# x and the adjacency diagonal loaded in ten groups of eight tiles along the stream, instead of whole ahead of it, in a sparse two-layer graph kernel

## The chip, the core and the metric

The kernel runs on one core of one Trainium2 chip, as one launch. The metric is the device time in microseconds (us) from start to end of an execution; three executions of the kernel before are given, and one more that the hardware profiler recorded. Engines: TensorE (PE; PEld is its weight load), VectorE (DVE), ScalarE (ACT), GpSimd (POOL), SyncE (SP, which here only issues DMAs). ACTq and SPq are the instruction queues of ScalarE and SyncE, from which they issue DMAs.

## What is computed

`adj` is a 10000 x 10000 float32 matrix, dense in memory, with about 0.02% of its entries and the whole diagonal nonzero. Two graph layers run on `x` (10000 x 128), with one normalisation behind each:

```
h  = item_feat @ W_item.T + b_item
x1 = layernorm(x + relu(adj @ h + (x @ W_user.T + b_user)))
d  = rowsum(adj) ** -0.5
x2 = layernorm(x1 + relu((d[:,None] * adj * d[None,:]) @ x1 @ W))
```

The output is `x2`. `adj` is 400 MB; everything else is small (`x` is 5.12 MB, the diagonal 40 KB).

## The kernel before

**Tiles.** The 10000 rows are cut into 79 tiles of 128 (the last has 16: `NFULL` is 78, `NT` 79, `REST` 16). The first stage reads all of `adj` once, tile by tile, and finds the nonzeros of each row; the second stage uses what was found and doesn't read `adj` again.

**The stream.** A tile of `adj` is 128 x 10000, in one of two buffers `adj_rows[0]`, `adj_rows[1]`. It is loaded in four pieces of 128 x 2500 (1250 KB each, `load` in SyncE's program, the DMA at L310). ScalarE takes the sign of each piece as bf16 (`sign`, L662). SyncE may load piece p of tile t once the sign of piece p of tile t - 2 is written (the wait at L309 on `s_sign[p]`), so at most eight pieces are under way. TensorE folds the signs with powers of two (`fold`, L496), VectorE reads columns out of the folded sums (`find`, L811 to L862; `entries`, L894), GpSimd gathers the values and the rows of `item` (L418, L422), VectorE builds a small scatter matrix (`scatter`, L864), TensorE multiplies (L531, L534), and VectorE adds `x`, normalises and writes `y` (`residual` L927, `norm` L939, the write of `y` at L949). Each engine has one program of 79 + 7 iterations, written out straight; a tile passes the steps at different iterations: sign in iteration t, find in t + 1, entries and gathers in t + 2, scatter in t + 4, products in t + 5, normalisation in t + 6, store in t + 7.

**SyncE's program (L305 to L327).** Tile 0 of `adj`; three weight matrices; the two biases, behind `s_const`; tile 1; then the whole of `x` but its last 16 rows in one DMA (L321, 128 partitions x 78 rows of 512 B), these 16 rows in another (L323); then a hardware loop (`Fori`) over pairs of tiles from tile 2 on, and the last tile.

**ScalarE's program (L653 to L716).** The diagonal of `adj`, 9984 elements of 4 B that lie 40004 B apart, in one DMA (L667); a wait for GpSimd's memsets (L669); the last 16 elements in another DMA (L670); then `sign` of tile 0, two copies of the transposed weights (L674) and the iterations. In iteration i ScalarE issues two small DMAs of its own besides: the tile's own rows of `item` (L708, 64 KB, for tile i - 2, which TensorE needs in iteration i + 3), and the store of `y` (L712, 64 KB, for tile i - 7). `y` has two buffers: VectorE waits at L948, before it writes `y` of a tile, for the store of the tile two before it. From iteration 5 on, ScalarE copies a tile of `x` (L687); the wait for `x`, for all of it, stands once, at L684.

**VectorE's program.** It waits for the whole diagonal (L792) before anything else: its constants (L793 to L809, among them the powers of two that `fold` needs), then the iterations. The diagonal is read in `find` (L859), in `scatter` (L872) and, in the second stage, by ScalarE (L727).

**TensorE** transposes two weight matrices (L486), waits for ScalarE's copies of them (L487), and then folds.

Of the kernel before, what the change touches and what calls it, by code (L numbers as in the profile page):

```python
# [27 lines left out]
def gnn_kernel(nc, x, adj, item, W_item, b_item, W_user, b_user, W1, out):  # L28
# [22 lines left out]
    OWN = (CH - 1) * P  # L51
    GROUPS = -(-NT // GROUP)
    RING2 = 2 * GROUP
    NF = 2 + SLOTS
# [6 lines left out]
    with ExitStack() as ctx:  # L61
# [6 lines left out]
        def sem(name):  # L68
            return ctx.enter_context(nc.semaphore(name))
# [90 lines left out]
        s_w = sem("weights_landed")  # L160
        s_x = sem("x_landed")
        s_wT = sem("weights_transposed")
# [16 lines left out]
        s_own = [sem(f"own_rows_landed{b}") for b in range(RING)]  # L179
        s_diag = sem("diagonal_landed")  # L180
        s_val = sem("values_masked")
# [87 lines left out]
        def stage(k, b, lag):  # L269
# [4 lines left out]
            return RING * kk + pp, kk, pp, 2 * kk + pp // 2, pp % 2  # L274

        def rows(t):

            return bass.ds(t * P, height(t))
# [4 lines left out]
        def live(t):  # L283
            return not isinstance(t, int) or 0 <= t < NT
# [20 lines left out]
        def _(sp):  # L305
            def load(k, b, r0, n=P):
                for p in range(PIECES):

                    sp.wait_ge(s_sign[p], 2 * k + b - 1 if not isinstance(k, int) or k else 0)  # L309
                    sp.dma_start(adj_rows[b][0:n, p * PW:(p + 1) * PW],  # L310
                                 adj[bass.ds(r0, n), p * PW:(p + 1) * PW]).then_inc(s_adj[b][p], 16)
# [8 lines left out]
            load(0, 1, P)  # L320
            sp.dma_start(xall[:, 0:NFULL, :],  # L321
                         x[0:NFULL * P, :].rearrange("(b p) d -> p b d", p=P)).then_inc(s_x, 16)
            sp.dma_start(xall[0:REST, NFULL, :], x[NFULL * P:N, :]).then_inc(s_x, 16)  # L323
            with sp.Fori(1, PAIRS) as k:
                for b in range(2):
                    load(k, b, k * (2 * P) + b * P)
            load(PAIRS, 0, NFULL * P, REST)  # L327
# [325 lines left out]
        def _(act):  # L653
# [12 lines left out]
            diag_view = adj_flat[0:(NFULL * P - 1) * (N + 1) + 1:N + 1, :].rearrange("(t p) o -> p (t o)", p=P)  # L666
            act.dma_start(diag[:, 0:NFULL], diag_view, allow_slow_non_contiguous=True).then_inc(s_diag, 16)  # L667
            tail_view = adj_flat[NFULL * P * (N + 1):(N - 1) * (N + 1) + 1:N + 1, :]
            act.wait_ge(s_zero, NZERO)  # L669
            act.dma_start(diag[0:REST, NFULL:NT], tail_view, allow_slow_non_contiguous=True).then_inc(s_diag, 16)  # L670
            sign(0, 0, 0, range(PIECES))
# [4 lines left out]
            def body(k, b):  # L676
# [5 lines left out]
                if live(t):  # L682
                    if isinstance(t, int) and t == 0:
                        act.wait_ge(s_x, 32)  # L684
                    act.wait_ge(s_wTc, 2)
                    act.wait_ge(s_xt, t)
                    nc.scalar.copy(xs[:, :], xall[:, t, :]).then_inc(s_xs, 1)  # L687
# [22 lines left out]
                if live(t):  # L710
                    act.wait_ge(s_y[p2], c2 + 1)
                    act.dma_start(y_dram[rows(t), :], y[p2][0:height(t), :]).then_inc(s_yst[p2], 16)  # L712

            iterations(act, body, LAG)
# [65 lines left out]
        def _(dve):  # L780
# [10 lines left out]
            dve.wait_ge(s_const, NCONST)  # L791
            dve.wait_ge(s_diag, 32)  # L792
            nc.vector.memset(bad[:, :], 0.0)  # L793
# [17 lines left out]
            def find(t, kk, pp, c2, p2):  # L811
# [13 lines left out]
                for lv in range(2):  # L825
# [31 lines left out]

                dve.wait_ge(s_codes, t + 1)
                link(nc.vector.scalar_tensor_tensor(out=listed[:, :], in0=diag[:, bass.ds(t, 1)], scalar=0.0,  # L859
                                                    in1=rowcodes[p2][:, 0:1], op0=ALU.is_gt, op1=ALU.add))  # L860
# [276 lines left out]
```

## Time and profile before

| | |
|---|---|
| three executions | 1435.04, 1437.76, 1438.18 us; median 1437.76 us |
| the profiled execution | 1435.29 us; its span, first to last instruction, 1433.6 us |
| busy, share of the span | PE 75%, DVE 76%, ACT 60%, POOL 47% |
| DMA | 454.65 MB moved, 317 GB/s on the mean |
| mean granted TensorE clock | 0.796 of full speed |

Busy time is a mean over the whole span. Here the span has parts with different limits: the stretch before ScalarE's first sign, the stream of `adj` up to about 1120 us, and the second stage from about 1184 us on. In the slices, the DMA line says how busy the core's 16 DMA engines were on the mean, and the GB/s line what they moved. Packets are the pieces in which the DMA engines move data; the time that they took is given by queue: q1 holds SyncE's DMAs, q10 ScalarE's, q0 GpSimd's, q8 and q14 bring instructions.

### The profile page before, as it was taken

The page shows a single profiled execution, that of the slowest core. Times are in us where ns is not written, and L with a number is a line of the kernel's source. Part 1 is how long each engine was busy: PE and PEld are TensorE (multiplying, and loading weights), DVE is VectorE, ACT ScalarE, POOL GpSimd, SP SyncE. Part 2 cuts the span into 40 slices and gives each one's busy share as a digit, 9 for nine tenths or more (in the row PEclk, how much of TensorE's full clock was granted, in tenths as well). Part 3 has the DMA queues.
Part 4 walks back from the last instruction along what each step waited for, and adds up shares of the span by engine and source line. Part 5 has one row for each costly group of instructions (what it writes and reads, how often), then busy time and mean ns, then how long its engine had stood idle before and what let it go on. Part 6 is the DMA issues. An engine that isn't in the chain of part 4 may idle for free.

```text
span 1433.6 us, 22319 instructions
## 1 busy us (share of the span) xinstructions
PE 1068.5 (75%) x5297; PEld 699.3 (49%) x5297; DVE 1085.2 (76%) x5980; ACT 865.6 (60%) x1268; POOL 670.7 (47%) x914
## 2 busy tenths in 40 slices
PE   0278888877888888778887878888787865676664
PEld 0135545454554554444554545545454555566554
DVE  0188888888888887888888788888886665777775
ACT  0597776777767676777777777777776511222221
POOL 0044444534444444444434353443434337888784
PEclk9987887897878787887888788788887565766776
DMA  9999999999999999999999999999997113333342
GB/s 349 265 409 407 408 409 409 408 411 410 410 404 404 398 387 399 370 399 379 382 395 400 366 406 402 398 399 392 395 394 252 25 25 82 95 94 94 97 97 61
DMA packets 124115, 454.65 MB, mean 317 GB/s; under 512 B 34450, under 2 KB 74852, under 8 KB 83988
## 3 DMA queue, kind: packets, MB, share of 16 engines
q1 hardware_dynamic: 59300, 410.46, 71.3%
q0 software_dynamic: 20864, 27.36, 7.7%
q10 hardware_dynamic: 43824, 15.42, 4.3%
q8 instruction: 45, 0.74, 0.2%
q14 instruction: 82, 0.67, 0.1%
HBM read 442.92 MB, written 10.24 MB: 316 GB/s over the span
## 4 chain that ended last, share of the span: by engine, by line
DMA 57%; POOL 11%; issue 11%; PE 9%; ACT 4%; ACTq 4%; DVE 3%; POOLq 0%; SPq 0%; DVEq 0%
DMA adj_rows<-in_adj_dram 57%; POOL G L449 8%; ACT signs L662 4%; ACTq L670 3%; PE bank L496 3%; PE bank L570 2%; PE bank L531 1%; PE bank L534 1%; POOL Gs L445 1%; POOL vix L443 1%; PE bank L520 1%; DMA G<-y_scratch,jix 1%; POOL vraw L418 0%; POOL G L422 0%; DMA G<-in_L_gnn_item_feat_dram,jix 0%
## 5 line engine op out<-in xcount | busy, mean ns | idle before, releaser
L662 ACT ACTIVATE signs<-adj_rows 128x2500 bf16<-128x2500 f32 (+1 forms) x316 | 720.7, 2281 | 133.2 <-DMA adj_rows<-in_adj_dram 128.8
L496 PE MATMUL bank<-signs,pow 128*128 128x500 bf16 (+1 forms) x1580 | 470.5, 437 | 244.0 <-ACT signs L662 200.0
L496 PEld LDWEIGHTS bank<-signs,pow 128*128 128x128 bf16 (+1 forms) x1580 | 145.2, 107 | 482.6 <-ACT signs L662 215.8
L412 POOL TENSOR_TENSOR vix<-rel,tile_base 128x3 uint32<-128x3 uint32 x79 | 15.0, 190 | 534.0 <-DVE rel L923 518.2
L418 POOL DMA_INDIRECT vraw<-in_adj_dram,vix x237 | 224.9, 949 | 74.0 <-issue 73.9
L422 POOL DMA_INDIRECT G<-in_L_gnn_item_feat_dram,jix x237 | 223.9, 945 | 72.2 <-issue 72.2
L570 PE MATMUL bank<-M,G 128*128 128x128 f32 x474 | 120.8, 382 | 84.1 <-DMA G<-y_scratch,jix 40.8
L449 POOL DMA_INDIRECT G<-y_scratch,jix x158 | 152.0, 962 | 40.0 <-issue 31.0
L570 PEld LDWEIGHTS bank<-M,G 128*128 128x128 f32 x474 | 96.9, 274 | 99.5 <-issue 57.4
L531 PE MATMUL bank<-M,G 128*128 128x128 f32 x632 | 117.9, 349 | 1.6 <-DMA G<-in_L_gnn_item_feat_dram,jix 1.6
L531 PEld LDWEIGHTS bank<-M,G 128*128 128x128 f32 x632 | 113.6, 268 | 1.8 <-issue 1.8
L695 ACT COPY aggT<-bank 128x128 f32<-128x128 f32 x79 | 21.0, 266 | 149.0 <-PE bank L534 148.7
L534 PE MATMUL bank<-M,ones_col 128*1 128x128 f32 x632 | 107.8, 328 | 0.0
L520 PEld LDWEIGHTS bank<-fields,steps_m 128*128 128x128 f32 x474 | 91.8, 261 | 22.9 <-issue 10.1
L743 ACT ACTIVATE sq<-mv 128x1 f32<-128x1 f32 x79 | 16.0, 203 | 137.2 <-DVE mv L1043 135.2
L520 PE MATMUL bank<-fields,steps_m 128*128 128x18 f32 x474 | 80.9, 303 | 4.1 <-DVE steps_m L886 4.1
L1009 DVE TENSOR_SCALAR M<-iota_e,rall,vall 128x128 f32<-128x128 f32 x237 | 81.7, 347 | 2.0 <-PE bank L570 2.0
L931 DVE SCALAR_TENSOR_TENSOR res<-bank,feat 128x128 f32<-128x128 f32 x79 | 22.7, 288 | 74.7 <-PE bank L545 74.7
L1017 DVE TENSOR_SCALAR zs<-bank,dinv 128x128 f32<-128x128 f32 x79 | 27.6, 349 | 63.9 <-PE bank L578 63.4
L534 PEld LDWEIGHTS bank<-M,ones_col 128*1 128x1 f32 x632 | 55.2, 97 | 38.9 <-issue 9.0
L874 DVE TENSOR_SCALAR M<-iota_e,rall,vall 128x128 f32<-128x128 f32 x237 | 67.5, 342 | 0.0
L817 DVE TENSOR_REDUCE lowest<-bank 128x1 f32<-128x500 f32 x79 | 53.6, 678 | 15.7 <-PE bank L496 12.5
(144 smaller groups left out, 1931.8 us busy)
## 6 DMA issues: line engine op xcount, KB each, us to landing
adj_rows<-in_adj_dram SPq DMA_DIRECT2D x312, 1250.0 KB, 24.8
G<-in_L_gnn_item_feat_dram ACTq DMA_DIRECT2D x78, 64.0 KB, 7.6
y_scratch<-y ACTq DMA_DIRECT2D x78, 64.0 KB
G<-y_scratch SPq DMA_DIRECT2D x78, 64.0 KB
out_dram<-y ACTq DMA_DIRECT2D x78, 64.0 KB
vraw<-in_adj_dram,vix POOLq DMA_INDIRECT x237, 5.8
G<-in_L_gnn_item_feat_dram,jix POOLq DMA_INDIRECT x237, 6.1
G<-y_scratch,jix POOLq DMA_INDIRECT x158, 2.6
```

What stands on the lines that cost most here:

```text
L418: pool.indirect_dma_start(vraw[pp][:, q:q + 1], None, adj_flat, bass.IndirectOffsetOnAxis(ap=vix[pp][:, q:q + 1], axis=0)).then_inc(s_vg[p ...
L422: pool.indirect_dma_start(G[pp][:, q, :], None, item, bass.IndirectOffsetOnAxis(ap=jix[pp][:, q:q + 1], axis=0)).then_inc(s_G[pp], 16)
L449: pool.indirect_dma_start(G[pp][:, q, :], None, y_dram, bass.IndirectOffsetOnAxis(ap=jix[pp][:, q:q + 1], axis=0)).then_inc(s2_G[pp], 16)
L496: last = nc.tensor.matmul(psM[pp][:, 0:CW], pow2[0:n, blk, :], signs[p][0:n, j * CW:(j + 1) * CW], start=(blk == 0), stop=(blk == NB - 1))
L520: last = nc.tensor.matmul(psF4[:, q, :], steps_m[:, q * P:(q + 1) * P], fields[p2_2][:, :], start=True, stop=True)
L531: nc.tensor.matmul(psA[:, 0:P], G[pp][:, q, :], M[p2][:, q, :], start=(q == 0), stop=(q == CH))
L534: last = nc.tensor.matmul(psA[0:1, P:2 * P], ones_col[:, :], M[p2][:, q, :], start=(q == 0), stop=(q == CH))
L570: last = nc.tensor.matmul(psA2[p2][:, 0:P], rows[q], M[p2][:, q, :], start=(q == 0), stop=(q == CH))
L662: nc.scalar.activation(signs[p][0:n, :], adj_rows[b][0:n, p * PW:(p + 1) * PW], ACT.Sign, accum_out=sgn[b][0:n, p:p + 1]).then_inc(s_sign[ ...
L817: nc.vector.tensor_reduce(lowest[:, :], m, AX_X, ALU.min)
L874: last = nc.vector.tensor_scalar(M[p2][:, q, :], iota_e[:, 0:P], rall[:, bass.ds(t * CH + q, 1)], vall[:, bass.ds(t * CH + q, 1)], ALU.is_ ...
L1009: ins = nc.vector.tensor_scalar(M[p2][:, q, :], iota_e[:, 0:P], rall[:, bass.ds(t * CH + q, 1)], vall[:, bass.ds(t * CH + q, 1)], ALU.is_e ...
```

## The change

`x` is loaded in ten groups of eight tiles (the tenth has six, and the 16 rows of the last tile by themselves), and so is the diagonal. Group 0 of each is loaded where the whole was: of `x` behind tile 1 on SyncE, of the diagonal first on ScalarE. Group g from 1 to 9 follows tile 8g - 6: SyncE issues it behind that tile's four loads, ScalarE at the end of that iteration, behind its own-row load and its `y` store. The last 16 rows of `x` go behind tile 77, the last 16 elements of the diagonal at the end of iteration 70. Groups alternate between two semaphores. The waits are at the first use of a group: ScalarE's in iteration 8g + 5, VectorE's in `find` of tile 8g; VectorE's wait ahead of its constants is gone. SyncE's loop over pairs of tiles is written out straight, with constants in its waits and addresses.

```diff
@@ SyncE
             load(0, 1, P)
-            sp.dma_start(xall[:, 0:NFULL, :],
-                         x[0:NFULL * P, :].rearrange("(b p) d -> p b d", p=P)).then_inc(s_x, 16)
-            sp.dma_start(xall[0:REST, NFULL, :], x[NFULL * P:N, :]).then_inc(s_x, 16)
-            with sp.Fori(1, PAIRS) as k:
-                for b in range(2):
-                    load(k, b, k * (2 * P) + b * P)
+
+            def load_x(g):
+                t0, t1 = g * XT, min((g + 1) * XT, NFULL)
+                sp.dma_start(xall[:, t0:t1, :],
+                             x[t0 * P:t1 * P, :].rearrange("(b p) d -> p b d", p=P)).then_inc(s_x[g % 2], 16)
+
+            load_x(0)
+            for t in range(2, NFULL):
+                load(t // 2, t % 2, t * P)
+                if t % XT == 2 and t // XT + 1 < XG:
+                    load_x(t // XT + 1)
+            sp.dma_start(xall[0:REST, NFULL, :], x[NFULL * P:N, :]).then_inc(s_x[(XG - 1) % 2], 16)
             load(PAIRS, 0, NFULL * P, REST)
@@ ScalarE
-            act.dma_start(diag[:, 0:NFULL], diag_view, allow_slow_non_contiguous=True).then_inc(s_diag, 16)
-            tail_view = adj_flat[NFULL * P * (N + 1):(N - 1) * (N + 1) + 1:N + 1, :]
+
+            def load_diag(g):
+                t0, t1 = g * XT, min((g + 1) * XT, NFULL)
+                act.dma_start(diag[:, t0:t1], diag_view[:, t0:t1],
+                              allow_slow_non_contiguous=True).then_inc(s_diag[g % 2], 16)
...
+            load_diag(0)
             act.wait_ge(s_zero, NZERO)
-            act.dma_start(diag[0:REST, NFULL:NT], tail_view, allow_slow_non_contiguous=True).then_inc(s_diag, 16)
             sign(0, 0, 0, range(PIECES))
...
-                    if isinstance(t, int) and t == 0:
-                        act.wait_ge(s_x, 32)
+                    if t % XT == 0:
+                        act.wait_ge(s_x[t // XT % 2], landed(t // XT))
...
                     act.dma_start(y_dram[rows(t), :], y[p2][0:height(t), :]).then_inc(s_yst[p2], 16)
+                if live(t0) and t0 % XT == 2 and t0 // XT + 1 < XG:
+                    load_diag(t0 // XT + 1)
+                if t0 == NFULL - 8:
+                    load_diag_tail()
@@ VectorE
-            dve.wait_ge(s_diag, 32)
...
                 dve.wait_ge(s_codes, t + 1)
+                if t % XT == 0:
+                    dve.wait_ge(s_diag[t // XT % 2], landed(t // XT))
```

## Rows read from the trace of the kernel before

**Rows 1.** The page of the whole execution: busy time, the span in 40 slices, and queues.

```profile
span 1433.6 us, 22319 instructions
...
PE 1068.5 (75%) x5297; PEld 699.3 (49%) x5297; DVE 1085.2 (76%) x5980; ACT 865.6 (60%) x1268; POOL 670.7 (47%) x914
...
PEclk9987887897878787887888788788887565766776
DMA  9999999999999999999999999999997113333342
GB/s 349 265 409 407 408 409 409 408 411 410 410 404 404 398 387 399 370 399 379 382 395 400 366 406 402 398 399 392 395 394 252 25 25 82 95 94 94 97 97 61
```

**Rows 2.** The page: shares of the chain that ended last, by engine.

```profile
DMA 57%; POOL 11%; issue 11%; PE 9%; ACT 4%; ACTq 4%; DVE 3%; POOLq 0%; SPq 0%; DVEq 0%
```

**Rows 3.** SyncE's queue, first 160 us (start, duration, instruction, count); 6.73: tile 1's fourth piece.

```profile
6.73 1.88 SPq L310 DMA_DIRECT2D adj_rows<-in_adj_dram  x1
...
8.83 2.43 SPq L321 DMA_DIRECT2D feat<-in_x_dram  x1
11.29 32.85 SPq L323 DMA_DIRECT2D feat<-in_x_dram  x1
53.91 104.96 SPq L310 DMA_DIRECT2D adj_rows<-in_adj_dram  x37
```

**Rows 4.** ScalarE and its queue, timeline of the first 130 us.

```profile
0.94 0.46 ACTq L667 DMA_DIRECT2D diag<-in_adj_dram  x1
2.74 47.20 ACTq L670 DMA_DIRECT2D diag<-in_adj_dram  x1
50.05 1.28 ACT L662 ACT_TABLE_LOAD   x1 [50.05 <-issue]
51.35 2.29 ACT L662 ACTIVATE signs<-adj_rows 128x2500 bf16<-128x2500 f32 x1
...
60.59 0.26 ACT L674 COPY WuT<-bank 128x128 f32<-128x128 f32 x1
```

**Rows 5.** Who waited for whom, first 110 us (total us, times, longest).

```profile
DVE bad L793 <- DMA diag<-in_adj_dram: 51.9, 1, 51.9
...
PE bank L496 <- ACT WuT L674: 43.3, 1, 43.3
```

**Rows 6.** Busy time by stretch: PE, PEld, DVE, ACT, POOL, clock, DMA share, GB/s.

```profile
2.00:47.00 45.00, 0.69 (x2) 0.29 (x2) 0.00 (x0) 0.00 (x0) 1.74 (x13) 1.00 1.04 344
47.00:55.00 8.00, 0.00 (x0) 0.00 (x0) 3.11 (x28) 4.93 (x4) 0.00 (x0) 1.00 0.69 15
```

**Rows 7.** DMA queues, 10 to 26 us: packets, MB, share of 16 engines.

```profile
DMA packets 2284, 6.46 MB, mean 404 GB/s; under 512 B 1272, under 2 KB 1658, under 8 KB 1658
...
q1 hardware_dynamic: 1142, 6.46, 99.2%
q10 hardware_dynamic: 1142, 0.00, 4.0%
```

**Rows 8.** DMA queues, 30 to 45 us (x and the diagonal).

```profile
DMA packets 3938, 4.04 MB, mean 269 GB/s; under 512 B 1969, under 2 KB 1969, under 8 KB 3938
...
q1 hardware_dynamic: 1969, 4.03, 98.8%
q10 hardware_dynamic: 1969, 0.01, 10.6%
```

**Rows 9.** DMA queues, 47.5 to 55 us (the diagonal alone, then nothing).

```profile
DMA  9999999994299950000000000000000000000009
...
q10 hardware_dynamic: 4989, 0.02, 58.6%
```

**Rows 10.** Waits of the whole execution, and those of SyncE's queue.

```profile
ACT signs L662 <- DMA adj_rows<-in_adj_dram: 128.8, 156, 5.0
...
SPq L310 <- ACT signs L662: 896.2, 306, 9.4
```

**Rows 11.** DMA issues with time to landing: one of 6.7 us, one of 53.9 us.

```profile
adj_rows<-in_adj_dram SPq DMA_DIRECT2D x1, 1250.0 KB, 22.6
...
adj_rows<-in_adj_dram SPq DMA_DIRECT2D x1, 1250.0 KB, 5.4
```

**Rows 12.** DMA queues and issues, 120 to 320 us (the stream).

```profile
DMA packets 15456, 81.68 MB, mean 408 GB/s; under 512 B 3569, under 2 KB 7047, under 8 KB 7767
...
q1 hardware_dynamic: 8632, 76.71, 93.7%
...
q8 instruction: 7, 0.11, 0.2%
q14 instruction: 11, 0.09, 0.1%
...
adj_rows<-in_adj_dram SPq DMA_DIRECT2D x58, 1250.0 KB, 24.9
G<-in_L_gnn_item_feat_dram ACTq DMA_DIRECT2D x15, 64.0 KB, 7.5
```

**Rows 13.** The tile adj_rows from 60 to 1060 us.

```profile
L310 SPq DMA_DIRECT2D adj_rows<-in_adj_dram x293: 332/333/333, 60.7 to 1059.2; - x147
...
DMA to landing us min/median/max: 7.9/24.8/27.3
```

**Rows 14.** DMA queues, 690 to 700 us, in 40 slices.

```profile
DMA  4997966276136266799798999799989997989979
...
adj_rows<-in_adj_dram SPq DMA_DIRECT2D x3, 1250.0 KB, 25.4
```

**Rows 15.** The page: the queues that bring instructions.

```profile
q8 instruction: 45, 0.74, 0.2%
q14 instruction: 82, 0.67, 0.1%
```

**Rows 16.** ScalarE's timeline, 431 to 448 us, then VectorE's, 461 to 462 us.

```profile
434.33 2.27 ACT L662 ACTIVATE signs<-adj_rows 128x2500 bf16<-128x2500 f32 x1
...
443.45 0.45 ACTq L712 DMA_DIRECT2D y_scratch<-y  x1
...
445.56 2.27 ACT L662 ACTIVATE signs<-adj_rows 128x2500 bf16<-128x2500 f32 x1
...
461.35 0.33 DVE L949 TENSOR_SCALAR y<-feat,rs 128x128 f32<-128x128 f32 x1
```

**Rows 17.** The tile adj_rows, whole execution: the loads, first and last start.

```profile
L310 SPq DMA_DIRECT2D adj_rows<-in_adj_dram x316: 311/333/1884, 0.9 to 1105.7; - x158
```

More of the change, by code:

```diff
@@ L52, in gnn_kernel @@
     GROUPS = -(-NT // GROUP)
+    XT = 8
+    XG = -(-NT // XT)
     RING2 = 2 * GROUP
@@ L160, in gnn_kernel @@
         s_w = sem("weights_landed")
-        s_x = sem("x_landed")
+        s_x = [sem(f"x_landed{g}") for g in range(2)]
         s_wT = sem("weights_transposed")
@@ L179, in gnn_kernel @@
         s_own = [sem(f"own_rows_landed{b}") for b in range(RING)]
-        s_diag = sem("diagonal_landed")
+        s_diag = [sem(f"diagonal_landed{g}") for g in range(2)]
         s_val = sem("values_masked")
@@ L274, in stage, with landed @@
             return RING * kk + pp, kk, pp, 2 * kk + pp // 2, pp % 2
+        def landed(g):
+            return 16 * (g // 2 + 1) + (16 if g == XG - 1 else 0)
         def rows(t):
@@ L666, in _, with load_diag_tail @@
             diag_view = adj_flat[0:(NFULL * P - 1) * (N + 1) + 1:N + 1, :].rearrange("(t p) o -> p (t o)", p=P)
-            act.dma_start(diag[:, 0:NFULL], diag_view, allow_slow_non_contiguous=True).then_inc(s_diag, 16)
-            tail_view = adj_flat[NFULL * P * (N + 1):(N - 1) * (N + 1) + 1:N + 1, :]
+            def load_diag(g):
+                t0, t1 = g * XT, min((g + 1) * XT, NFULL)
+                act.dma_start(diag[:, t0:t1], diag_view[:, t0:t1],
+                              allow_slow_non_contiguous=True).then_inc(s_diag[g % 2], 16)
+            def load_diag_tail():
+                tail_view = adj_flat[NFULL * P * (N + 1):(N - 1) * (N + 1) + 1:N + 1, :]
+                act.dma_start(diag[0:REST, NFULL:NT], tail_view,
+                              allow_slow_non_contiguous=True).then_inc(s_diag[(XG - 1) % 2], 16)
+            load_diag(0)
             act.wait_ge(s_zero, NZERO)
-            act.dma_start(diag[0:REST, NFULL:NT], tail_view, allow_slow_non_contiguous=True).then_inc(s_diag, 16)
             sign(0, 0, 0, range(PIECES))
```

## The prediction

> **What bounds the kernel now.** I read the page first [rows 1, 2]: no engine is busy for more than 76% of the span, while the DMA line stands at 9 in 30 of the 40 slices, and the chain that ended last is 57% DMA. But GB/s isn't even: about 408 in most slices, 265 in the second. So I read the start by itself. SyncE issues the fourth piece of tile 1 at 6.73 us, then x at 8.83 us, and is held for 32.85 us on the DMA behind it; its next load, tile 2's first, goes out at 53.91 us [rows 3]. ScalarE is held on its second diagonal DMA for 47.20 us, loads its table at 50.05 us and takes the first sign at 51.35 us [rows 4]. VectorE waits 51.9 us for the diagonal, and TensorE 43.3 us for the weights that ScalarE copies behind its four signs [rows 5]. Nearly nothing is computed in this time, but up to 47 us the DMA engines are full; only from 47 to 55 us do they move next to nothing, 15 GB/s [rows 6]. That hole is what can be won. The waits of 50 us are not.
>
> Then I read the packets. From 10 to 26 us (tiles 0 and 1) the diagonal's queue q10 gets one packet for each of q1's, 1142 each, and the mean is 404 GB/s [rows 7]. From 30 to 45 us, with x, it is again one to one, but x's packets hold 2 KB and the mean is 269 GB/s [rows 8]. What is left of the diagonal, some 5000 packets, then runs alone [rows 9].
>
> The stream is limited by DMA, although ScalarE waits for pieces only 128.8 us in all. SyncE waits 896.2 us for signs, that is, each load goes out when a buffer comes free [rows 10], and lands 24.8 us later, while a piece takes 3.1 us of transfer (1.28 MB at 408 GB/s) [rows 11, 12, 13]: seven to eight pieces are always queued. 293 loads from 60.7 to 1059.2 us make 13.68 us a tile [rows 13]. Where the mean DMA share falls to 2 or 3 tenths for a moment, landings still take 25.4 us [rows 14]. I read this so: some of the 16 engines have run dry there while at least one is late, and a piece lands with its last engine. The late engine is never idle, so extra bytes aren't free in those dips either.
>
> **The parts of the change, and their sum.**
>
> 1. The hole. ScalarE's first sign no longer waits behind a held DMA, but for tile 0's first piece. From there each sign follows its piece, SyncE loads tile 2 behind group 0 of x, and the engines go on without a gap. Before, tile 2's first piece landed at 53.91 + 5.4 = 59.3 us; tile 1's last at 6.73 + 22.6 = 29.3 us [rows 3, 11]. After, tile 2's first lands at 29.3, plus group 0 of x (0.524 MB at 269 GB/s, 1.9 us), plus 3.1 us: 34.3 us. **Gain 25.0 us.** VectorE's constants and the weight copies now lie under tiles 0 and 1. They end at about 20 us (tile 0's last piece lands some four pieces before 29.3 us, and its sign takes 2.3 us), and what follows takes ScalarE 9.1 us a tile at least (four signs of 2.28 us) against 12.5 us of transfer.
>
> 2. x comes back. Groups 1 to 9 hold 4.59 MB. They go at x's own rate of 269 GB/s, 17.1 us, or at the stream's 408 GB/s, 11.2 us, if it was the diagonal's packets between that slowed x [rows 8, 12]. In rows 8, q1 fills 98.8% of the time by itself, so I take x's own rate: **cost 17.1 us**, and 1.9 us a group. ScalarE needs group g in iteration 8g + 5, some eleven iterations after SyncE issues it: its new wait finds it landed. The pieces of `adj` that are 1.28 MB each and keep 408 GB/s with seven or eight queued say that a load's own start and end cost nothing here [rows 11, 12, 13]. The Trainium skill (DMA: Bandwidth & Descriptors, Anatomy of one DMA) speaks against cutting x up: it gives, for DMAs on GpSimd's path, a fixed 2.0 us each beside the bytes at 436 GB/s, so an estimate by that page is 3.2 us for each group, 28.8 us in place of 17.1, and the sum would be a loss of 6.0 us. No run here shows such a price for queued loads.
>
> 3. The diagonal comes back. Groups 1 to 9 hold 8960 packets. Alone, 4989 took 58.6% of 16 engines for 7.5 us, 14 ns each on an engine, so 7.9 us for 8960 over 16 engines at most [rows 9]. Between large packets 1142 lowered 408 to 404 GB/s over 16 us, 0.16 us, so 1.2 us for 8960 [rows 7, 12]. In the stream they lie between large packets: **cost 1.2 us**. VectorE needs group g seven iterations (96 us) after its issue. Group 0 has 1024 packets and is through at about 20 us by the rate of rows 7, before the first `find`.
>
> 4. Straight code. The instruction queues brought 18 packets in 200 us beside the stream [rows 12]. SyncE's loop needed none; 304 loads written out, one or two instructions of some 64 B each (the two queues brought 1.41 MB for 22319 instructions [rows 1, 15]), are 19 to 39 KB, two to five fetches. q14's 11 packets took 0.1% of 16 engines for 200 us, 0.3 us each: 0.6 to 1.5 us if they all fall on the late engine. **Cost 1.0 us.** The 304 register moves that go cost SyncE nothing, as it waits 896 us anyway.
>
> 5. Issue time. Nine more DMAs on ScalarE at 0.46 us [rows 4] lie in front of signs that mostly wait for data; nine on SyncE, at up to 2.4 us each [rows 3], lie before loads with 24.8 us in hand. A group of x put behind eight pieces may hold SyncE until the queue has room; then the queue is full, and nothing starves. Nothing is moved on GpSimd. **No cost.**
>
> Sum: 25.0 - 17.1 - 1.2 - 1.0 = 5.7 us. The profiled execution (1435.29 us, span 1433.6 us) would become 1429.6 us; the median shown stands 2.5 us higher, so 1437.8 - 5.7 = 1432.1 us. All later stages only move forward. Bounds: with x at 408 GB/s, the diagonal at nothing and 0.6 us of code the gain is 13.2 us (1424.6 us); with x at 269 GB/s and a sixth dearer on the late engine (20 us), the diagonal at 7.9 and code at 1.5 us it is -4.4 us (1442.2 us).
>
> **New waits on q10.** A diagonal group puts 64 packets on each engine, and q10 gets one for each q1 packet, 0.37 us (8632 packets on 16 engines in 200 us [rows 12]). So it drains in 24 us, and the own rows and the `y` store of the next iteration (13.7 us later, 8 packets each) wait for the rest: (64 - 37 + 16) x 0.37 + 2 = 18 us in place of the 7.5 us of an own-row load [rows 12]. VectorE writes that `y` buffer again 17.9 us after the store's issue (443.45 to 461.35 us [rows 16]), so its wait is 0 to a few us, nine times. Behind it are VectorE's next `find`, TensorE, ScalarE's signs. But signs that are late by up to some 20 us only use up the queue, and ScalarE catches up: it can do a tile in 11.2 us (434.33 to 445.56 us [rows 16]) against 13.7 us, 2.5 us a tile, 20 us in the eight tiles to the next group. Cost 0.
>
> **The rivals.**
>
> A, given back in full: x on the late engine and the diagonal at their upper prices, or the hole less of a hole than it looks. 1436 to 1442 us. For it: the upper prices are rows too. Against: rows 7.
>
> B, hidden: x costs nothing once the mean rate has fallen under 408 GB/s, from about 460 us on [rows 1]. Tiles from about 32 on get five groups there, 5 x 1.9 = 9.5 us less: 1422.6 us. Against it: landings of 25 us in the dips [rows 14].
>
> C, slower: ScalarE is held again. L670 was held until its predecessor was nearly through [rows 4]. If the next own-row DMA (L708) is held in the same way behind a diagonal group, and if the group drains at the pace of an own-row load (up to 0.8 us a packet, 51 us) rather than at 0.37 us, ScalarE stands still for up to 37 us, nine times. It decides from about 20 us on, where queue and catch-up are used up; at 22 us each group costs 2 us, 18 us in all: 1450 us. Against it: 64 packets an engine are a tenth of the 624 that held L670, and the hold ended before all had landed.
>
> D, slower: each further transfer costs a fixed time. Tile 2's first piece took 5.4 us into idle engines against 3.1 us of transfer, so 2.3 us; nine x groups at that price are 20.7 us: 1452.8 us. That is the mechanism of the Trainium skill's fixed cost, named in part 2. Against D: the pieces are queued eight deep and keep 408 GB/s, where such a price on each 3.1 us piece would leave 235.
>
> E, no effect: something else than L670 holds the first sign to 50 us. I see nothing that could.
>
> **How the numbers follow.** Forecast as summed 0.58; A 0.17, of which about 0.05 ends slower; E 0.02; B 0.11; C 0.08; D 0.04. Likeliest, so predicted: 1432 us. A measurement of this kernel can tell some 0.2% (2.9 us) from no change: 1434.9 and 1440.6 us. The forecast's own range is 1427 to 1436 us; of its chance 0.04 ends within 0.2%. Faster: 0.54 + 0.11 = 0.65. Slower: 0.05 + 0.08 + 0.04 = 0.17. Same: 0.04 + 0.12 + 0.02 = 0.18. The range of 1424 to 1442 us takes in the bounds, A and half of B's spread, and leaves out C, D and the rest of B.
>
> **What would show it.** In the changed profile: ScalarE's first sign between 6 and 8 us; no slice of DMA under 9 before about 1100 us; tile 2's first piece landing near 34 us; the second slice near 400 GB/s in place of 265; adj_rows landing still at about 24.8 us. If ACTq shows DMAs of over 10 us behind a diagonal group, it is C. If the store's wait at L949 shows more than 10 us each time and landings fall well under 20 us, the cover of the queue is gone. If the last adj load goes out less than 3 us earlier than 1105.7 us [rows 17], the hole was paid back.

## The result and the profile after

The changed kernel took 1422.88 us in the median (four executions, 1422.01 to 1426.02) against 1436.93 us (1435.04 to 1438.18): ratio 0.9907, 95% interval 0.9888 to 0.9927, that is 13.4 us less (10.5 to 16.1). Timed again beside other kernels (below) the ratio was 0.9919. The forecast was 5.7 us less. The direction holds, and so does the hole as its cause; the size does not. The profiled execution took 1422.77 us, its span is 1421.1 us.

The page after, whole execution; these lines answer to [rows 1].

```profile
span 1421.1 us, 21614 instructions
...
PE 1052.7 (74%) x5297; PEld 692.3 (49%) x5297; DVE 1078.7 (76%) x5980; ACT 860.4 (61%) x1268; POOL 671.4 (47%) x914
...
DMA  9999999999999999999999999999998113333332
GB/s 379 401 408 407 370 408 407 364 407 409 360 403 399 394 395 408 378 388 410 390 364 409 402 359 406 372 404 403 410 406 302 25 29 83 98 95 95 93 97 60
```

The first 30 slices of the DMA line stand at 9, as before; the difference is in the GB/s. The first two slices rise from 349 and 265 to 379 and 401: the hole and the slow stretch of x are gone. From the fifth slice on, every third slice or so stands at 359 to 394, where before slices 3 to 14 stood at 398 to 411: these are the groups of x. So the trade is the one forecast, a large gain ahead of the stream against many small losses in it.

ScalarE's timeline after, from the start; it answers to [rows 4].

```profile
0.94 0.46 ACTq L682 DMA_DIRECT2D diag<-in_adj_dram  x1
6.44 1.28 ACT L674 ACT_TABLE_LOAD   x1 [6.44 <-DMA adj_rows<-in_adj_dram]
7.74 2.29 ACT L674 ACTIVATE signs<-adj_rows 128x2500 bf16<-128x2500 f32 x1
...
34.19 2.29 ACT L674 ACTIVATE signs<-adj_rows 128x2500 bf16<-128x2500 f32 x1 [3.01 <-DMA adj_rows<-in_adj_dram]
```

No diagonal DMA of tens of us is left on ACTq. The first sign waits for data alone and starts at 7.74 us instead of 51.35; tile 2's first sign starts at 34.19 us, as its piece lands. The forecast had that landing at 34.3 us.

SyncE's queue after; it answers to [rows 3].

```profile
8.46 2.57 SPq L330 DMA_DIRECT2D feat<-in_x_dram  x1
11.08 15.59 SPq L316 DMA_DIRECT2D adj_rows<-in_adj_dram  x4
26.71 0.43 SPq L330 DMA_DIRECT2D feat<-in_x_dram  x1
```

The stretches of [rows 6] after the change (the columns are as there): 401 GB/s from 2 to 47 us, and 403 from 47 to 55 us, where before it was 15.

```profile
2.00:47.00 45.00, 21.61 (x74) 9.24 (x75) 17.85 (x111) 29.93 (x27) 3.04 (x16) 0.85 1.02 401
47.00:55.00 8.00, 6.00 (x19) 3.13 (x18) 4.90 (x23) 5.09 (x5) 4.92 (x6) 0.50 1.03 403
```

Who waited for whom after, whole execution (total us, times, longest); these answer to [rows 10] and to the signs of trouble that the prediction named.

```profile
DVE y L975 <- DMA y_scratch<-y: 87.8, 8, 13.7
ACT signs L674 <- DMA adj_rows<-in_adj_dram: 76.0, 81, 5.0
...
SPq L316 <- ACT signs L674: 889.9, 260, 17.6
```

VectorE does wait for the `y` store, eight times and up to 13.7 us, where the prediction said 0 to a few us. All loads of `adj` after, by their line; these answer to [rows 13, 17].

```profile
L316 SPq DMA_DIRECT2D adj_rows<-in_adj_dram x316: 310/328/18210, 0.9 to 1090.6; - x158
...
DMA to landing us min/median/max: 8.1/22.2/31.6
```

Landings take 22.2 us in the median (before 24.8), so the queue of pieces was used up only in part. The last load goes out at 1090.6 us in place of 1105.7.

One line of the page must not be misread: the chain that ended last is now 8% DMA [rows 2], and all its shares add up to about a third. It was followed back only to about 940 us, that is through the second stage and the end of the stream; that says nothing about what limits the rest of the stream, which is still the DMA.

**Where the time went.** I took the start of the first sign of tile 8 and of tile 76, the last sign, and the start of the second stage (SyncE's first own-row load there) from the timelines of all runs. Times in us, of one profiled execution each:

| kernel | tile 8 | tile 76 | between | last sign | second stage |
|---|---|---|---|---|---|
| before | 144.0 | 1089.4 | 945.4 | 1136.6 | 1183.3 |
| after | 118.5 | 1079.2 | 960.7 | 1126.7 | 1170.5 |
| after, again (e12) | 118.6 | 1078.0 | 959.4 | 1126.6 | 1169.2 |
| e1 diagonal in groups only | 132.5 | 1081.7 | 949.2 | 1128.2 | 1171.9 |
| e2 x in groups only | 127.0 | 1082.8 | 955.8 | 1131.0 | 1176.0 |
| e3 straight code only | 142.6 | 1093.3 | 950.7 | 1139.2 | 1183.2 |
| e4 diagonal's tail moved | 150.8 | 1097.0 | 946.2 | 1143.7 | 1189.1 |
| e14 no diagonal in the stream | 115.8 | 1068.7 | 952.9 | 1118.0 | 1165.0 |
| e15 no x in the stream | 116.9 | 1062.8 | 945.9 | 1111.4 | 1156.5 |

At tile 8 the changed kernel is 25.5 us ahead, with group 1 of x and of the diagonal already paid; at tile 76 it is 10.2 us ahead (11.4 in e12). Against e3, whose loads are those of the kernel before, it is 24.1 us at tile 8 and 14.1 us (15.3) at tile 76, so one profile of the kernel before is good to some 4 us there. The 2.6 us more at the second stage are no effect: between last sign and second stage kernels that are the same there differ by 42.6 to 47.0 us. Kernels without x in the stream take 945 to 951 us between the two signs, so a few us of this column are scatter as well. The three with neither x nor groups of the diagonal in it (before, e3, e4) take 947.4 us on the mean.

### The profile page after: what moved, and what is told of

It reads as the page before. It is cut to its first block and busy times, and to the rows that moved or that the text cites. A ratio compares the mean times of both kernels' runs of the same rounds, so it can differ in the third digit from the quotient of the medians.

```text
span 1421.1 us, 21614 instructions
## 1 busy us (share of the span) xinstructions
PE 1052.7 (74%) x5297; PEld 692.3 (49%) x5297; DVE 1078.7 (76%) x5980; ACT 860.4 (61%) x1268; POOL 671.4 (47%) x914
## 5 line engine op out<-in xcount | busy, mean ns | idle before, releaser
L508 PE MATMUL bank<-signs,pow 128*128 128x500 bf16 (+1 forms) x1580 | 454.7, 425 | 189.8 <-ACT signs L674 188.6
L975 DVE TENSOR_SCALAR y<-feat,rs 128x128 f32<-128x128 f32 x79 | 24.7, 313 | 90.3 <-DMA y_scratch<-y 87.8
L1035 DVE TENSOR_SCALAR M<-iota_e,rall,vall 128x128 f32<-128x128 f32 x237 | 81.2, 345 | 2.1 <-PE bank L582 2.1
L714 ACT COPY xT<-bank 128x128 f32<-128x128 f32 x79 | 20.0, 253 | 98.0 <-PE bank L537 97.5
## 6 DMA issues: line engine op xcount, KB each, us to landing
adj_rows<-in_adj_dram SPq DMA_DIRECT2D x312, 1250.0 KB, 22.2
```

The costliest lines, as they stand in the source:

```text
L508: last = nc.tensor.matmul(psM[pp][:, 0:CW], pow2[0:n, blk, :], signs[p][0:n, j * CW:(j + 1) * CW], start=(blk == 0), stop=(blk == NB - 1))
L1035: ins = nc.vector.tensor_scalar(M[p2][:, q, :], iota_e[:, 0:P], rall[:, bass.ds(t * CH + q, 1)], vall[:, bass.ds(t * CH + q, 1)], ALU.is_e ...
```

## The experiments

Each kernel ran beside the kernel before, whose median was between 1433.9 and 1436.9 us. Ratios are against it, with their 95% intervals; 0.0010 is 1.4 us.

**Parts by themselves: e1, e2, e3.** e1 makes only the diagonal's edits; x stays whole and SyncE's loop stays.

```diff
+            load_diag(0)
             act.wait_ge(s_zero, NZERO)
-            act.dma_start(diag[0:REST, NFULL:NT], tail_view, allow_slow_non_contiguous=True).then_inc(s_diag, 16)
...
+                if live(t0) and t0 % XT == 2 and t0 // XT + 1 < XG:
+                    load_diag(t0 // XT + 1)
```

> The diagonal in ten groups, as changed; x whole behind tile 1 and SyncE's loop, as before. Theory H (all of the gain is that ScalarE is no longer held, so that the DMA engines have no hole; bytes cost the same wherever they stand): as the changed kernel, 1421 to 1426 us, ratio 0.988 to 0.993; ScalarE's first sign near 7.7 us; no slice of low DMA; tile 2's first piece later than 34 us by about the time of groups 1 to 9 of x (17 us), so near 51 us, with no gap. Rival S (the gain is that x lies in the stream, partly hidden there): most of the gain gone, 1430 to 1436 us.

1423.94 us, ratio 0.9927 (0.9906 to 0.9947). Nearly all of the gain comes with the diagonal's part alone, which is the one that frees ScalarE. Its DMA view of 2 to 102 us, in 2.5 us slices:

```profile
GB/s 320 400 440 412 420 340 424 408 440 416 340 289 291 297 293 289 295 373 436 420 420 428 432 420 404 415 347 385 402 412 408 384 385 406 416 410 399 396 405 410
```

There is no hole. And x, with no diagonal beside it, moves at 289 to 297 GB/s, not at the 269 of [rows 8]: part of x's slowness there came from the diagonal's packets. This was the first sign against step 2's price.

e2 makes only x's edits; the diagonal stays whole ahead of the first sign, with its last 16 elements behind it.

> x in ten groups and SyncE's code straight, as changed; the diagonal whole, its second DMA ahead of the first sign and VectorE's wait ahead of its constants, as before. Theory H: ScalarE stays held until the diagonal is nearly through; that is earlier than 50 us, since x no longer stands between its packets (tiles 0 and 1 and group 0 end near 31 us, then some 7000 packets alone at the rate of rows 9, about 5 us): first sign at 36 to 40 us, a hole of some 8 to 12 us in place of 8 us, and x paid in the stream: 1434 to 1441 us, no gain. Rival S: 1421 to 1427 us.

1428.37 us, 0.9952 (0.9933 to 0.9971): a gain of 6.9 us, where theory H had said none. ScalarE's timeline, and below it the DMA view of 0 to 100 us in 2.5 us slices:

```profile
2.74 30.87 ACTq L683 DMA_DIRECT2D diag<-in_adj_dram  x1
33.72 1.28 ACT L674 ACT_TABLE_LOAD   x1 [33.72 <-issue]
35.02 2.29 ACT L674 ACTIVATE signs<-adj_rows 128x2500 bf16<-128x2500 f32 x1
```

```profile
GB/s 56 352 408 440 400 399 369 416 412 400 424 271 48 4 0 160 432 408 416 412 368 410 420 419 418 425 420 424 418 399 351 431 416 391 395 398 416 396 406 401
```

The hold lasts 30.87 us in place of 47.20. Behind tile 1 and group 0 of x there is nothing left on q1, so the diagonal's packets go alone from then on and are done 16 us earlier. Nearly all of this theory H had foreseen: the first sign comes at 35.02 us, and the hole, from 30 to some 38 us, is about as long as before (SyncE's tile 2 goes out at 37.42 us). At tile 8 e2 is 17.0 us ahead, as x's transfer no longer stands in front. What H had wrong is the price that x then pays in the stream: between tiles 8 and 76 e2 takes 955.8 us, 8.4 us more than the mean of the kernels with neither, where 17.1 us for all groups had been charged.

e3 only writes SyncE's loop out straight.

> Only SyncE's loop over pairs of tiles written out straight; x, the diagonal and all waits as before. Both theories: within 2 us of before (1435 to 1439 us), the three more fetches of q14 that the changed kernel's page shows (85 for 82) costing 1 us at most. Rival: if the straight code itself brings the 7 us that the prediction lacked (SyncE issues without register moves and branches), 1428 to 1431 us.

1434.59 us, 0.9998 (0.9977 to 1.0018): nothing, where step 4 charged 1.0 us; a cost of that size could not be told from none here.

**Is it the hold alone? e4.** The diagonal stays whole; only its last 16 elements move to the end of iteration 70, and VectorE waits in `find` of tile 0.

```diff
             act.wait_ge(s_zero, NZERO)
-            act.dma_start(diag[0:REST, NFULL:NT], tail_view, allow_slow_non_contiguous=True).then_inc(s_diag, 16)
...
+                if t0 == NFULL - 8:
+                    act.dma_start(diag[0:REST, NFULL:NT], tail_view, ...)
...
-            dve.wait_ge(s_diag, 32)
```

> The smallest edit that frees ScalarE: x whole, diagonal whole at the start, SyncE's loop, all as before; only the DMA of the diagonal's last 16 elements is issued in iteration 70, and VectorE's wait for the diagonal stands in find of tile 0 (and of the last tile). Theory H: the signs of tiles 0 and 1 run under the loads, tile 2's and 3's loads are queued behind x, and while VectorE waits to 50 us for the diagonal the DMA engines go on: 1421 to 1427 us. Rival G (the groups are needed, as VectorE and ScalarE stay behind by what they waited): the wait only moves from ScalarE to VectorE and to ScalarE's next DMA, and the hole comes back: 1430 to 1438 us.

1443.67 us, 1.0063 (1.0041 to 1.0086): slower than before, and by more than the rival said. The first sign is early (7.83 us), but this only moves the trouble. ScalarE's timeline, and below it who waited in the first 110 us:

```profile
62.31 24.49 ACTq L707 DMA_DIRECT2D G<-in_L_gnn_item_feat_dram  x1
```

```profile
DVE listed L862 <- DMA diag<-in_adj_dram: 57.2, 1, 57.2
```

And the packets of e4 from 55 to 72 us, while `adj` streams, behind the landing of the diagonal's first DMA:

```profile
diag<-in_adj_dram ACTq DMA_DIRECT2D x1, 39.0 KB, 86.9
...
q1 hardware_dynamic: 797, 7.01, 99.2%
q10 hardware_dynamic: 797, 0.00, 2.6%
```

One to one, as in [rows 7]: as soon as large packets run beside them, the diagonal's small ones get one turn for each large one. So starting the stream early stretches the rest of the diagonal (it lands 86.9 us after its issue), VectorE waits 57.2 us for it, and the own rows behind it on q10 hold ScalarE for 24.49 us. This is rival C's mechanism, and it happens when the whole diagonal is in front. The groups of the diagonal are therefore needed: they bring both the early sign and a short queue.

**What a group costs, by doubling: e5, e6, e11.** Each loads its groups once more into a spare tile; nobody reads it.

```diff
+                    sp.wait_ge(s_spare, 16 * (g - 1))
+                    sp.dma_start(spare[:, 0:n, :], x[...]).then_inc(s_spare, 16)
```

e5 doubles x's groups 1 to 9:

> The changed kernel, with groups 1 to 9 of x loaded twice, the second time into a spare buffer that nothing reads: the price of x in the stream by itself. Against the changed kernel (1422.9 us): if x goes there at the rate it has alone (292 GB/s in the run with the diagonal in groups), 15.7 us more, 1439 us; if its bytes cost as those of adj (408 GB/s), 11.2 us more, 1434 us; if it is hidden in part, under 8 us more, below 1431 us; with the 269 GB/s of my prediction, 17.1 us, 1440 us.

1436.95 us, 1.0012 (0.9997 to 1.0026), some 14 us above the changed kernel (11 to 17): about 1.6 us for each group of eight tiles. That lies between the prices named for the stream's rate (11.2 us) and for x's own (15.7 us), and does not tell them apart.

e6 doubles the diagonal's groups on ScalarE's queue:

> The changed kernel, with groups 1 to 9 of the diagonal loaded twice on ScalarE's queue, the second time into a spare buffer: 128 packets an engine in place of 64 before the next y store. My theory: the packets themselves cost nothing; but they drain in some 47 us in place of 24, so VectorE's wait at the write of y (87.8 us in eight waits, up to 13.7 us each, in the changed kernel) grows to some 30 us each, ScalarE's signs fall behind by more than the 20 us that queue and catch-up cover, and the DMA engines run dry: 5 to 15 us a group, 1460 to 1550 us. Rival (the wait costs nothing however long, as it only delays the store): within 3 us of the changed kernel.

1450.98 us, 1.0096 (1.0072 to 1.0121), 28 us above. The sign is right, the size far below what I expected. ScalarE's timeline shows a hold of the own-row DMA behind the doubled group:

```profile
177.86 11.77 ACTq L731 DMA_DIRECT2D G<-in_L_gnn_item_feat_dram  x1
```

Who waited in e6:

```profile
ACT signs L676 <- issue: 163.5, 28, 15.5
```

So rival C is real at twice the packets (28 waits, the longest 15.5 us), and there the median landing falls to 16.3 us: the cover of the queue shrinks. At the single dose it does not decide.

e11 doubles them too, but has all diagonal groups on SyncE's queue:

> The diagonal's groups 1 to 9 twice, both times from SyncE, the second into a spare buffer: the price of 8960 packets of 4 B by themselves, against 1422.2 us of the run with the groups once on SyncE. Theory (no more than the 9 ns for which a packet holds an engine, 560 packets on each): 5 us more, 1427 us. If they cost nothing: 1422 us. With the 14 ns of rows 9: 8 us more, 1430 us.

1435.28 us, 1.0009 (0.9992 to 1.0026), 13 us above e7, where I expected 5: missed. By the signs, 4.4 us of it lie ahead of tile 8 (123.9 us against 119.5 in e7), 1.8 us between tiles 8 and 76, and the rest behind, most of it between the last sign and the second stage, where 4 us are scatter. Doubling overstates what one dose costs, as e14 then showed.

**The waits for the y store: e7, e9.** e7 issues the diagonal's groups from SyncE; e9 gives `y` four buffers instead of two.

```diff
-        y = [sb(f"y{b}", [P, D]) for b in range(2)]
+        y = [sb(f"y{b}", [P, D]) for b in range(4)]
```

> The changed kernel, but groups 1 to 9 of the diagonal are issued by SyncE behind the same group of x, so nothing of them stands before ScalarE's own rows and y stores. Theory (eight waits of VectorE for the y store, 87.8 us in all, are covered by the queue of adj pieces): 1421 to 1425 us, as the changed kernel, with VectorE's waits gone. Rival (part of them comes through): 1414 to 1420 us. If 64 packets of 4 B in a row on q1 cost as the diagonal alone did (14 ns each), up to 8 us is added to either.

> The changed kernel with four y buffers in the first stage in place of two, so that VectorE doesn't wait for a y store that is queued behind a group of the diagonal; nothing else moves. Theory (those waits, 87.8 us in all, are covered by the queue of adj pieces): same as the changed kernel, 1421 to 1425 us, with the waits at the write of y gone and ScalarE waiting more for adj again. Rival (with the diagonal on SyncE the waits went, but a price of the packets in a row came, and the two cancelled): 1415 to 1419 us here.

e7: 1422.18 us, 0.9906 (0.9884 to 0.9927). e9: 1423.52 us, 0.9916 (0.9896 to 0.9936). In both, the eight waits of up to 13.7 us are gone, and the time stays. The 87.8 us of waiting cost nothing that shows (the intervals allow 4 us): the queue covers them, as "New waits on q10" argued, even though each is longer than it said.

**Does a transfer have a fixed price? e10, e16, e8.** e10 loads x in 39 groups of two tiles (the diagonal's groups on SyncE, as in e7).

```diff
+                if t % 2 == 0:
+                    load_x(t // 2)
```

> x in 39 groups of two tiles, each behind the loads of an even tile, and the diagonal's groups 1 to 9 on SyncE: groups of 16 packets an engine instead of 64, which leave SyncE's queue full of adj pieces. Theory (x costs what its bytes cost at x's own rate, however it is cut): 1421 to 1425 us. Rival (part of the price of a group of eight is that SyncE is held behind it and adj pieces go out late): 1416 to 1420 us. Rival (each DMA has a fixed price of its own, 2.3 us as into idle engines): 29 more DMAs, 1440 us and more.

1420.17 us, 0.9893 (0.9871 to 0.9916). Twenty-nine more DMAs, and the time does not rise. The Trainium skill (DMA: Bandwidth & Descriptors, Anatomy of one DMA) gives 2.0 us of fixed cost for a DMA on GpSimd's path; paid one after the other that would be an estimated 58 us for twenty-nine. For loads queued behind others the run shows nothing of the kind. Rival D falls with it: its 2.3 us apiece would have been 67 us more. e16 is the same kernel again:

> x in 39 groups of two tiles and the diagonal's groups on SyncE's queue, timed again beside the two above. If the smaller groups gain anything, it is again 2 to 3 us below the changed kernel: 1418 to 1421 us, and the stretch between the first signs of tiles 8 and 76 is 955 to 958 us. If the first time was chance: 1422 to 1424 us and 959 to 961 us.

1419.36 us, 0.9899 (0.9877 to 0.9921). Twice the time lies 2 to 3 us below the changed kernel, but the intervals overlap, and the stretch between the signs is 957.1 and 957.5 us against 960.7 and 959.4. It is likely a little better; shown it is not. Nor do these two decide the rival by which SyncE's hold behind a group is part of its price: x's small groups hold SyncE no more, but the diagonal's groups, here on its queue, still do, for 17 to 19 us in seven of nine places.

e8 splits each x group by partitions into two DMAs, of 120 and 8:

> The changed kernel, with each group of x loaded as 120 partitions and 8 partitions in two DMAs. A DMA over 128 partitions is spread evenly over the 16 engines; 120 and 8 can't be, so some engines carry less of x. Theory L (one engine is late in the stream, since the instruction fetches lie on it, and it alone sets the pace): if that engine is among those that carry less, x costs it little and the time falls by up to 15 us, to 1408 us; if it is among the others, x costs up to an eighth more, 1 to 2 us. Rival (all engines set the pace together): 1423 to 1426 us. The time alone can't tell the second case of L from the rival.

1447.28 us, 1.0074 (1.0051 to 1.0097), 24 us above the changed kernel: both theories missed. SyncE's queue shows the second DMA held for 19.75 us, and the DMA view of 150 to 160 us shows a mean of 255 GB/s:

```profile
134.41 19.75 SPq L336 DMA_DIRECT2D feat<-in_x_dram  x1
```

```profile
DMA packets 1649, 2.55 MB, mean 255 GB/s; under 512 B 218, under 2 KB 1428, under 8 KB 1476
```

The pair's semaphore counts 25 increments, one of them at the issue of each DMA, where two whole DMAs have 32. I read this as 15 engines for the one and 8 for the other, so the load is uneven, but by far less than the cost. Why the split costs so much stays open.

**The terms by themselves: e14, e15.** e14 leaves out groups 1 to 9 of the diagonal and its last 16 elements (the diagonal there is 1.0), e15 groups 1 to 9 of x and its last 16 rows (x there is 0).

```diff
-                if t % XT == 2 and t // XT + 1 < XG:
-                    load_x(t // XT + 1)
-            sp.dma_start(xall[0:REST, NFULL, :], ...)
```

> The changed kernel without groups 1 to 9 of the diagonal and without its last 16 elements; the diagonal beyond tile 7 is set to 1.0 by a memset. Two readings of what these 8976 small packets cost in the stream. H: next to nothing; the time is that of the changed kernel less 0 to 3 us, 1419 to 1424 us, and the stretch between the first signs of tiles 8 and 76 is 957 to 961 us, as in the changed kernel. R: they cost what their doubling on SyncE's queue added, some 13 us; then 1408 to 1412 us and 948 to 950 us. The prediction's own term was 1.2 us.

> The changed kernel without groups 1 to 9 of x and without x's last 16 rows; x beyond tile 7 is set to 0 by a memset. H: x in the stream costs 1.5 to 1.7 us a group, 13.5 us for all of it: 1407 to 1411 us, and the stretch between the first signs of tiles 8 and 76 is 946 to 950 us, as in kernels that have no x in it. P, the prediction's term: 17.1 us, so 1404 to 1407 us and 944 to 946 us. B: x is hidden in the stream; 1420 to 1423 us and 958 to 961 us. At 408 GB/s it would be 11.2 us: 1411 to 1413 us.

e15: 1408.34 us, 0.9826 (0.9806 to 0.9847). The changed kernel's two ratios have a mean of 0.9913, so x costs 0.0087, 12.5 us (9 to 16). Its stretch between the signs is 945.9 us, 14.1 us less than the changed kernel's (mean of its two), in which 7.75 of the 8.75 groups' worth lie: 15.9 us for all. H's time is met; the stretch falls on the border of H and P. x costs 12.5 to 16 us, less than the 17.1 charged. This is its price beside the diagonal's groups: e2 and e14, which have x in the stream and no groups of the diagonal, take 955.8 and 952.9 us there, 8.4 and 5.5 us more than the kernels with neither.

e14: 1416.37 us, 0.9888 (0.9866 to 0.9909): the diagonal costs 3.6 us, with an interval that reaches from nothing to 7; the stretch is 7.2 us shorter. That is more than H allowed, and R's size is not reached. So the 1.2 us of step 3 were too few, if anything. The two leave-outs may not be added: together x and the diagonal cost 12.6 us between the two signs (960.1 us, the mean of the changed kernel's two, against 947.4), not 14.1 + 7.2, and the diagonal's groups without x (e1 and e15, 949.2 and 945.9 us) cost nothing that shows.

The DMA views of 140 to 170 us (0.75 us slices), in which x's group of tile 10 passes, lay this side by side. After the change:

```profile
GB/s 379 428 391 403 427 427 427 413 427 432 380 340 339 328 309 106 124 55 95 190 280 411 366 388 427 436 420 439 395 443 392 398 437 403 426 365 422 391 398 396
DMA packets 3302, 10.84 MB, mean 361 GB/s; under 512 B 686, under 2 KB 2222, under 8 KB 2350
```

Without the diagonal (e14):

```profile
GB/s 427 427 413 427 427 432 412 407 392 399 392 326 326 333 224 273 225 399 409 408 425 413 427 400 427 427 427 397 384 408 233 84 237 395 378 463 415 394 436 429
DMA packets 3134, 11.31 MB, mean 377 GB/s; under 512 B 490, under 2 KB 2026, under 8 KB 2122
```

Without x (e15):

```profile
GB/s 407 373 427 427 427 436 408 421 392 390 408 380 422 380 413 435 409 346 387 432 427 427 388 423 422 436 371 411 436 410 414 400 368 385 383 423 385 414 414 414
DMA packets 2559, 12.20 MB, mean 407 GB/s; under 512 B 788, under 2 KB 1300, under 8 KB 1412
```

SyncE's queue after the change, 128 to 151 us:

```profile
130.16 0.45 SPq L330 DMA_DIRECT2D feat<-in_x_dram  x1
133.03 18.21 SPq L316 DMA_DIRECT2D adj_rows<-in_adj_dram  x1
```

The reader is to see three things. Without x there is no dip, though the diagonal's packets are there. With x there is first a shelf at 326 to 340 GB/s, x's packets, and then dips, down to 55 GB/s in the changed kernel, and in e14 to 224 at once and 84 some 12 us later. And the first dip begins as a hold ends: SyncE is held on the load behind the group of x from 133.03 to 151.24 us and issues nothing, and at 151.25 us the rate falls from 309 to 106 GB/s, to be back at 411 in the slice of 155.75 us. The same is seen at groups 2 to 8 of x: SyncE is held 10.1 to 18.2 us, and the rate (mean of 1 us) falls under 270 GB/s within 2 us of the release; in e14 the hold ends at 150.8 us, and in e15 there is none after 25 us. In these 30 us 1.36 MB less are moved with x than without, 3.3 us at 407 GB/s; finally some 1.6 us a group remain. A reading that fits, but that no run isolates: most engines run dry under the hold while a few are late, and the late ones set the pace, so most of the dip is made up. The lateness can be read from the 16 increments of a load's semaphore, if each stands for one of the 16 engines. For loads issued from 500 to 800 us the last comes 14.3 us behind the one before it in the kernel before (median), and 4.5 us in the changed kernel.

**The changed kernel again: e12.**

> The changed kernel once more, beside the three above: 1421 to 1426 us, ratio 0.988 to 0.993. It is the measure for the other three, and a second profile shows what of the late stretches (from tile 8 to tile 76, and from the last sign to the second stage) is the same each time.

1422.82 us, 0.9919 (0.9897 to 0.9942).

## Why the prediction was right in direction and wrong in size

**Step 1, the hole (+25.0 us).** Right in kind, 1 to 2 us too small. The first sign at 7.74 us, tile 2's sign at 34.19 us and the absence of a gap came as written. Gross of x's group 1 (1.6 to 1.8 us), the gain at tile 8 is 27.1 to 27.3 us against the kernel before, and some 25.8 against e3. What I had left out is the restart: before, the queue had run empty, and tile 3's first piece, alone in its DMA view at its issue (65.84 us), landed late:

```profile
adj_rows<-in_adj_dram SPq DMA_DIRECT2D x1, 1250.0 KB, 7.9
```

That is 73.7 us, 4.9 us behind tile 2's last piece at 68.8, where 3.1 us is the pace: 1.8 us more. A hole is followed by a second, smaller one, as the loads behind it depend on signs that were late too.

**Step 2, x comes back (-17.1 us): this is the step that failed, the term with the largest miss.** It took "x's own rate" of 269 GB/s from [rows 8], since q1 filled 98.8% of the time there. But that rate was one with a diagonal packet beside each of x's; alone x moves at about 292 (e1), and in the stream its price is 12.5 to 16 us (e15), 14 by doubling (e5). The step had named 11.2 us as the other price and set it aside; what was measured lies between the two. The argument "q1 is busy nearly all the time, so its rate is its own" is the error: the shares of q1 and q10 in rows 8 add up to 109%, so a queue's packets are counted as busy also while others' packets go between them.

**Step 3, the diagonal (-1.2 us).** Measured 3.6 us with an interval of nothing to 7 (e14): perhaps 2 us dearer, not shown apart from 1.2. Its packets matter mostly in company with x's (e1 and e15 against e14).

**Step 4, straight code (-1.0 us).** Not to be seen (e3).

**Step 5 and the new waits (0).** The new waits cost nothing that shows: e7 and e9 take them away and gain nothing, although each was up to 13.7 us. The argument on SyncE was wrong: it said that while a group holds SyncE the queue is full and nothing starves, but at the end of the hold of 18.21 us the rate falls to 55 to 124 GB/s. What this costs lies within x's 12.5 to 16 us and was not measured apart; since x's bytes alone are 11.2 us at the stream's 408 GB/s, an estimate of its most is 5 us.

**The sum.** The terms taken one at a time (27.2 for the hole, 14 for x, 3.6 for the diagonal) leave 9.6 us, but they count twice what x and the diagonal cost only together. Stretch by stretch it adds up. At tile 8 the changed kernel is 24.1 to 25.5 us ahead, where the prediction has 22.9 (25.0 less group 1 of x and of the diagonal). From tile 8 to 76 it loses 12.6 us, where steps 2 to 4 charged some 17 for the 7.75 groups in it. That makes 11.5 to 12.9 us, and the two timings say 13.4 and 11.6. So of the 7.7 us that the forecast lacked, about 4.5 came from the stream, x above all, and 1.2 to 2.6 from the hole; what is left is within the scatter of single profiles.

**The rivals.** A (given back in full) is out. B gave 1422.6 us, which is nearly the measured time, but that is luck: with five groups free it leaves 7.6 us for x, where e15 says 12.5 (9 to 16) and e5 14 (11 to 17). Between the first signs of tiles 40 and 76, where B has x free, the changed kernel took 502.8 us, e12 506.0, e5 with x doubled 513.7, and e15 without x 497.9. Between tiles 8 and 40 it was 458.0, 453.3, 457.8 and 448.0. Whether early or late groups are dearer these profiles don't show. C needs twice the diagonal packets (e6), or the diagonal whole (e4). D is out (e10, e16). E is out.

## What to carry to other kernels

Look for an issuing engine that is held on a DMA: the cost isn't the wait shown, but the time in which no transfer is queued, plus a second, smaller gap when the queue fills again. If a rate is to price a moved transfer, take it from a stretch in which nothing else goes between its packets, and carry the lower bound as seriously as the upper. Before two edits are made together, try the one that frees the engine alone: here the diagonal's groups gave 10.5 us, and x's groups on top 2 us more, which the intervals don't tell from nothing. And when a moved transfer holds its issuing engine, look at the rate where the hold ends: a queue that was full at its start can have run dry by then.

## What the runs showed of the hardware that was not expected

- Small packets take turns with large ones, one to one, also over long stretches (e4, 797 against 797 in 17 us). Speeding up the large stream thus slows the small one: the whole diagonal lands 86.9 us after its issue in place of about 50. The Trainium skill (DMA: Bandwidth & Descriptors, Queues, rings and completion order) has the queues of an engine served in turn by packet, and this trace agrees with its 797 and 797.
- How long an issuing engine is held depends on what else moves: 47.20 us before, 30.87 us in e2, for the same DMA.
- SyncE was held up to 18.21 us on the load behind a 512 KB group of x; it issued nothing meanwhile, and at the release the rate fell to 55 to 124 GB/s for some 3 us.
- Splitting 128 partitions into 120 and 8 cost 24 us over the kernel (e8), and the rate fell to 255 GB/s over 10 us while a group passed. Not explained.
- Queued loads of 128 KB cost no more than those of 512 KB (e10 and e16 against e7).
